# The experts' down products take turns in one ring of six PSUM banks with the up products

**Trace summary.** The page is one execution under the profiler, slowest core; times in us unless marked ns, Lnnn a source line. Parts: engine busy times, 40 slices in busy tenths (PEclk is TensorE's granted clock), DMA queues, the critical chain, the costliest instruction groups (busy, mean ns, idle before and its releaser), DMA issues.

```text
span 954.5 us, 13194 instructions
## 1 busy us (share of the span) xinstructions
PE 937.9 (98%) x4895; PEld 779.0 (82%) x4895; DVE 527.7 (55%) x972; ACT 447.3 (47%) x831; POOL 268.8 (28%) x243
## 2 busy tenths in 40 slices
PE   8999999999999999999999999999999999999998
PEld 4768868878799999998888888888888888888786
DVE  6754453685657666685564564334333335687544
ACT  3656565423255455573343353353342343345775
POOL 1533221300366765563310153041140230010000
PEclk9999999999999999999999999999999999999999
DMA  8030001202436443432503003003003012000011
GB/s 297 24 122 18 18 1 67 78 28 100 107 89 150 156 129 129 122 111 76 179 23 133 23 23 133 1 0 133 1 1 133 0 39 94 1 1 1 0 45 45
DMA packets 22193, 67.49 MB, mean 71 GB/s; under 512 B 4514, under 2 KB 11954, under 8 KB 19314
## 3 DMA queue, kind: packets, MB, share of 16 engines
q1 hardware_dynamic: 16546, 40.15, 11.5%
q0 software_dynamic: 5440, 26.50, 9.5%
q10 hardware_dynamic: 144, 0.00, 0.0%
HBM read 55.09 MB, written 9.45 MB: 68 GB/s over the span
## 4 chain that ended last, share of the span: by engine, by line
PE 91%; DVE 4%; issue 2%; ACT 1%; DMA 1%; POOL 0%; SPq 0%; ACTq 0%; DVEq 0%; POOLq 0%
PE banks L1087 20%; PE banks L1089 19%; PE banks L1088 19%; PE banks L1320 5%; PE banks L1321 5%; PE banks L1322 5%; PE banks L1179 3%; PE banks L1163 2%; PE banks L1372 2%; PE banks L1371 2%; PE banks L1170 1%; PE banks L1358 1%; PE banks L1359 1%; PE banks L1247 1%; DMA weight_stage<-in_cond_w 1%
## 5 line engine op out<-in xcount | busy, mean ns | idle before, releaser
L1087 PE MATMUL banks<-input_hi,mlp_hi 128*128 128x512 f32 x376 | 149.6, 398 | 0.0
L1089 PE MATMUL banks<-input_hi,mlp_lo 128*128 128x512 f32 x376 | 149.4, 397 | 0.0
L1088 PE MATMUL banks<-input_lo,mlp_hi 128*128 128x512 f32 x376 | 148.9, 396 | 0.0
L1582 ACT CAST hidden_hi<-hidden 128x512 fp32r<-128x512 f32 x96 | 59.6, 621 | 165.4 <-DVE hidden L1987 111.3
L2177 POOL TENSOR_TENSOR mlp_lo<-weight_stage,mlp_hi 128x768 fp32r<-128x768 f32 x32 | 59.0, 1842 | 179.2 <-ACT mlp_hi L1556 179.2
L1993 DVE TENSOR_TENSOR hidden_lo<-hidden,hidden_hi 128x512 fp32r<-128x512 f32 x96 | 66.4, 692 | 62.0 <-ACT hidden_hi L1582 60.3
L1987 DVE SCALAR_TENSOR_TENSOR hidden<-banks,L_expert_weight,gelu 128x512 f32<-128x512 f32 x64 | 48.1, 751 | 90.8 <-PE banks L1089 88.0
L1576 ACT ACTIVATE gelu<-banks 128x512 f32<-128x512 f32 x96 | 57.6, 600 | 68.0 <-PE banks L1089 67.9
L1088 PEld LDWEIGHTS banks<-input_lo,mlp_hi 128*128 128x128 f32 x376 | 71.0, 189 | 16.2
L1089 PEld LDWEIGHTS banks<-input_hi,mlp_lo 128*128 128x128 f32 x376 | 70.7, 188 | 16.6
L1087 PEld LDWEIGHTS banks<-input_hi,mlp_hi 128*128 128x128 f32 x376 | 70.6, 188 | 16.2
(11 more groups left out here) (333 smaller groups left out, 2176.7 us busy)
## 6 DMA issues: line engine op xcount, KB each, us to landing
weight_stage<-in_packF SPq DMA_DIRECT2D x8, 1536.0 KB, 7.8
weight_stage<-in_shared SPq DMA_DIRECT2D x2, 3072.0 KB, 10.1
expert_output<-y_rows SPq DMA_DIRECT2D x40, 128.0 KB
weight_stage<-in_cond_w SPq DMA_DIRECT2D x4, 512.0 KB, 5.5
residual<-in_xT SPq DMA_DIRECT2D x4, 512.0 KB, 10.8
first_half_swapped<-first_half SPq DMA_DIRECT2D x16, 128.0 KB, 2.1
routed_input<-x_rows SPq DMA_DIRECT2D x16, 128.0 KB, 1.7
weight_stage<-in_ffn_w SPq DMA_DIRECT2D x2, 1024.0 KB, 8.9
```

What stands on the lines that cost most here:

```text
L1087: pe.matmul(o, wh, dh, start=(i == 0), stop=False)
L1088: pe.matmul(o, wh, dl, start=False, stop=False)
L1089: last = pe.matmul(o, wl, dh, start=False, stop=(i == len(terms) - 1))
L1582: act.copy(hiD[n % 4][:, :], prod_t[n % 2][:, :]).then_inc(done)
```

**Starting point.**

| what | value |
|---|---|
| time, median of 3 | 951.24 us (950.78 to 951.25) |
| span of the profiled execution | 954.5 us |
| TensorE matmuls (PE) busy | 937.9 us, 98% |
| TensorE weight loads (PEld) busy | 779.0 us, 82% |
| VectorE (DVE) busy | 527.7 us, 55% |
| ScalarE (ACT) busy | 447.3 us, 47% |
| GpSimd (POOL) busy | 268.8 us, 28% |
| share of the chain that ended last | PE 91%, DVE 4%, issue 2%, ACT 1%, DMA 1% |

**Computes.**

```python
cap = int(N * K * CF / E)                        # 640 slots for each of the 8 experts
exp_batches = jnp.zeros((E, cap, d), x.dtype).at[flat_e, pos_safe].set(x[tok], mode='drop')
h = jnp.einsum('ecd,edf->ecf', exp_batches, W1)  # d = 256, f = 1024
inp, gate = jnp.split(h, 2, axis=-1)
h = jax.nn.gelu(inp, approximate=False) * gate
exp_out = jnp.einsum('eci,eid->ecd', h, W2)      # i = 512, d = 256
gathered = exp_out[flat_e, jnp.minimum(pos_safe, cap - 1)]
contrib = jnp.where(keep, gates_f, 0.0)[:, None] * gathered
out = jax.ops.segment_sum(contrib, tok, num_segments=N)
```

**Modification.** The ring "work" of the experts' stage becomes the six banks 0, 1, 2, 3, 6, 7 in plain rotation, and the down products draw from it as well, so that an expert's 21 products follow each other through it and the next expert begins three banks on. Each product, up or down, then waits for the reader of the product six before it. The transposes keep their banks 4 and 5, and nothing else changes: no instruction that computes or moves data is added, left out or put elsewhere in its engine's order.

```diff
-    use("work", [(n,) for n in (0, 1, 2, 3, 6, 7) * 2 + (0, 1, 2, 3)])
+    use("work", [(n,) for n in (0, 1, 2, 3, 6, 7)])
     use("turn3", [(4,), (5,)])
-    use("down3", [(6,), (7,)])
...
     def down_expert(e):
         for j in range(ST):
-            product("down3", "w2", e, j)
+            product("work", "w2", e, j)
```

**Estimate beforehand.** The prediction took TensorE as the bound in the experts' stage, with no work added. Removed waits for down-product copies summed to 0.7 to 1.4 us, of which 0.8 us was taken, giving 950.4 us, range 949.4 to 951.5 us.

**After the run.** The edit hardly moved the run time (-0.16%).

| kernel | median | lowest to highest | runs |
|---|---|---|---|
| before | 951.01 us | 950.27 to 951.69 us | 20 |
| changed | 949.37 us | 948.61 to 950.39 us | 20 |

The ratio is 0.9984 with a 95% interval of 0.9978 to 0.9990: the change takes 1.6 us (0.16%) off, with an interval of 1.0 to 2.1 us. The direction was as predicted; the gain is twice the 0.8 us that the sum took, and its time lies at the very edge of the predicted range (949.4 to 951.5 us). A change within 0.2% had been given a chance of 0.85.

The account below looks back on a forecast made before the run.

Parts of the forecast that it names:

- the sum: Experts' stage: removed waits on the chain give 0.7 to 1.4 us less, of which 0.8 us was taken.
- TensorE is the bound: Experts' stage: TensorE's matmuls busy 24.66 and 24.51 of 25 us in windows with a down-bank wait; the change adds no work.
- no new wait on a bank appears: Shared ring: products whose distance shrinks from nine or seven to six follow a down product or copy already finished.
- what is removed lies on the chain: Down products: all the removed waiting lies on the chain, as TensorE is never far from its bound before or after.
- The distance of six: Last down product of expert 6: a distance of six gives VectorE several microseconds more than it needs.
- the term for the waits: TensorE's waits for down-product copies: 0.7 us by matmuls in two cases, 1.4 us by weight loads in three; 0.8 taken.
- something may come back as a later wait: VectorE, busy 21.05 of 25 us in that window: part of the 0.7 to 1.4 us may return as a later wait.
- a worse rhythm of VectorE and ScalarE: Hidden tiles of next down products: new waits about 2.5 us above those removed, 953.7 us; slower by over 0.2%, chance 0.04.

**Why the prediction was right in its direction and too small in its size.**

**Main cause of the outcome.** The kernel gained 1.6 us (951.01 to 949.37 us, interval 1.0 to 2.1 us) because a down product no longer waits until VectorE has copied out the down product two before it. With two banks of their own, the down products stood for that copy in experts 3, 6 and 7; with the shared ring of six they do not. The proof is a kernel that leaves the up products' banks alone and gives the down products just one bank more, a third: 949.43 against 950.82 us, the same gain. With one bank for all of them the kernel took 974.85 us. With two banks, four extra copies (1.8 us together) at the first down product of six experts cost 5.9 us; with the ring of six they cost 2.1 us.

**Where it sits.** The largest part is expert 6, whose down products take 8.93 us before and 8.01 us after. With the third bank in expert 6 alone the kernel took 950.04 us, with it everywhere else 950.26 us, against 950.80 us. Expert 3 gives 0.3 us (8.43 to 8.12 us) and expert 7 0.2 us (8.36 to 8.14 us, in the kernel with the third bank; another kernel with two banks there took 8.64 us, which would make it 0.5). Together that is 1.4 to 1.7 us, which covers the 1.6 and the 1.4 us measured. The changed kernel's own profile does not show the part of expert 7, as is said below.

**Right: TensorE is the bound and only its waits for copies count.** The prediction said that the change adds no work and only removes waits, that no new wait on a bank appears, and that what is removed lies on the chain. The trace after has no wait of TensorE for `y_rows`, and the time won by the down products of experts 3 and 6 isn't lost again in the up products: those of experts 1 to 7 take 14.4 to 14.9 us in both kernels, none of them more than 0.01 us longer than before. The distance of six, by which the prediction explained the removal, is more than is needed: three banks were enough. The Trainium skill asks for such rotation ("Perfetto Trace Analysis", section "Matmuls": independent groups should rotate through different PSUM banks so that the evacuation of one overlaps the next). The runs agree, with a number: against three banks two cost 1.4 us, one costs another 24.0 us, and the ring of six shows no gain over three (949.37 and 949.43 us).

**Too small: the term for the waits.** The prediction had two numbers for the same stalls, 0.7 us from the idle time of matmuls and 1.4 us from that of weight loads, and took 0.8 us, next to the lower one, since a part might come back as a later wait on VectorE. The measured 1.6 us (1.0 to 2.1) leaves the 0.8 us out and fits the 1.4 us of the weight loads. The predicted time, 950.4 us, was 1.0 us too high: 0.8 us by this term and 0.2 us by the time of before, which was 951.24 us in three runs and 951.01 us in twenty.

Matmul rows hide part of each stall: a matmul is drawn 0.28 us long while the next one starts 0.12 us after it, so the first 0.16 us of a stall look busy. The last down product of expert 6, in the kernel before, shows it:

```profile
417.68 0.28 PE L1089 MATMUL banks<-ffn_w_hi,expert_hidden_lo 128*128 128x256 f32 x1
...
418.44 0.19 PEld L1087 LDWEIGHTS banks<-ffn_w_hi,expert_hidden_hi 128*128 128x128 f32 x1 [0.69 <-DVE y_rows L1926]
...
418.67 0.28 PE L1088 MATMUL banks<-ffn_w_lo,expert_hidden_hi 128*128 128x256 f32 x1
```

Its idle time is given as 0.49 us by matmuls, but from start to start there are 418.44 - 417.68 = 0.76 us, where 0.12 are usual, which is 0.64 us; and the next matmul comes 0.23 us later instead of 0.12. That is 0.75 us at a row of 0.49. A stall under 0.16 us gets no idle time at all. The product before had one, visible only from start to start (416.26 - 415.93 = 0.33 us, 0.20 in the kernel with the third bank):

```profile
415.79 0.41 DVE L1926 COPY y_rows<-banks 128x256 f32<-128x256 f32 x1
415.93 0.44 PE L1247 MATMUL banks<-identity,gathered 128*128 128x128 f32 x2
...
416.26 0.39 PE L1087 MATMUL banks<-ffn_w_hi,expert_hidden_hi 128*128 128x256 f32 x1
416.48 0.28 PE L1088 MATMUL banks<-ffn_w_lo,expert_hidden_hi 128*128 128x256 f32 x1
```

Expert 6 comes to 0.75 + 0.15 = 0.90 us in this count (the second term is 0.13 us before the product and 0.02 us behind its first matmul), and the kernel that has the third bank in expert 6 alone took 0.91 us less for it. The kernel with one down bank has the same bias at scale: 16.7 us more waiting than before by matmuls, 23.2 us more by weight loads, and a loss of 24.0 us. With two banks and the four extra copies it was 4.5 and 5.6 us, for a loss of 5.9 us.

Wait by wait the weight loads are less exact, and that their 1.4 us is so near the gain is partly luck: 0.69 us in expert 6 stand for 0.9 won, but 0.49 us in expert 3 for 0.3. In expert 3 the third down product still starts 0.35 us after the transposes ahead of it when it has a third bank (0.63 us before, 0.14 us where nothing holds it), so another wait stood behind the copy; its cause was not followed up.

The Trainium skill says that matmul busy time is no good measure of how close a kernel is to roofline, because pipelined instructions look smaller in the trace, and points to the busy share of weight loads beside the FLOPs reached ("Perfetto Trace Analysis", section "Identifying the Most-Contended Engine"). The trace agrees that weight loads are the better row to read, but here the matmuls look larger, 0.28 us at steps of 0.12, and it is the stalls between them that look smaller.

**Partly right: something may come back as a later wait.** In the profiled execution of the changed kernel expert 7 took 9.04 us, 0.9 more than with the third bank (8.14), because TensorE came to a transpose of `y_first` before the gather of `y_second` had landed, for which VectorE stood 2.20 us:

```profile
430.27 0.48 DVE L1966 SCALAR_TENSOR_TENSOR y_first<-y_second,route_gates,y_first 128x256 f32<-128x256 f32 x1 [2.20 <-DMA y_second<-expert_output,route_rows]
...
430.81 0.71 PE L1270 MATMUL banks<-identity,y_first 128*128 128x128 f32 x4 [0.39 <-DVE y_first L1966]
```

That execution took 950.34 us, 1.0 us above the median of 949.37, and only 2 of the 20 timed runs were that slow; so it looks like an occasional loss. It is read from one trace and wasn't isolated by a run. The slower way that the prediction named, a worse rhythm of VectorE and ScalarE with 2.5 us of new waits (953.7 us), did not come: the slowest of the 20 timed runs took 950.39 us. The gather waits, by way of a store, for the last copy of expert 6, which VectorE makes 10.6 us after the stage's first down product before (421.66 - 411.05) and 10.7 us after it in the changed kernel (416.59 - 405.85): TensorE got earlier by 0.9 us within these products, this copy did not. The same holds in the kernel with the third bank, which had no such loss (10.6 us, expert 7 in 8.14 us), so this alone does not bring it about.

**What made VectorE late in expert 6.** Between its copies it converts the slot numbers and builds the comparison tiles. One such tile takes 0.48 us when GpSimd is idle and 1.41 to 1.61 us when a GpSimd subtraction is under way, and it then ends about 0.3 us after that operation, as the timeline of before shows on both engines:

```profile
413.13 1.86 POOL L2177 TENSOR_TENSOR mlp_lo<-weight_stage,mlp_lo 128x768 fp32r<-128x768 f32 x1 [3.71 <-ACT mlp_lo L1544]
413.18 1.84 DVE L1932 CAST tiny<-token_of_slot 128x5 f32<-128x5 int32 x1
415.05 0.48 DVE L1933 TENSOR_SCALAR slot_is_of_token<-numbers_from_one,tiny 128x512 fp32r<-128x512 f32 x1
415.60 1.84 POOL L2177 TENSOR_TENSOR mlp_lo<-weight_stage,mlp_lo 128x768 fp32r<-128x768 f32 x1 [0.61 <-ACT mlp_lo L1544]
416.12 1.61 DVE L1933 TENSOR_SCALAR slot_is_of_token<-numbers_from_one,tiny 128x512 fp32r<-128x512 f32 x1
```

The operation on 5 columns took 1.84 us and ended with GpSimd's (415.02 and 414.99 us), while VectorE's copies out of PSUM kept their 0.41 us under the same GpSimd work. The Trainium skill has this as a port pair that VectorE and GpSimd share and that one of them holds for a whole instruction ("SBUF — State Buffer", section "Who interferes with whom"), with copies, casts and operations of a tensor with a scalar among those that can take it; the trace agrees, as both VectorE operations end with GpSimd's or just behind it. That this lateness goes when GpSimd is free is inferred from these rows and was not tried in a run.

**What to carry to other kernels.**

Count the distance from a product to the product whose reader it waits for. Two banks were enough for a reader that comes on time and cost time where the reader had other work; a third bank had the whole gain here. The ring of six also took most of a still later reader (2.1 us lost instead of 5.9 us); whether three banks would do that was not tried. Size TensorE's stalls from weight loads or, better, from start to start, not from the idle time ahead of matmuls, which here left out 0.16 us or more of every stall, and all of a short one. And when one ring is widened, look for the next narrow one behind the same reader: here, by the waits in the trace, the two banks of the transposes.

**What was not expected of the hardware.**

VectorE's operation on a tile of 128 x 5 took as long (1.84 us) as the GpSimd subtraction that had begun 0.05 us earlier, and the comparison tile took three times as long beside GpSimd as alone (1.41 to 1.61 against 0.48 us). Copies from PSUM beside the same GpSimd work were not slowed (0.41 us).
